# Attention whose phases are not separated by a common event

### Which function is being tuned?

```python
h = _layernorm(x) * (1 + ca) + sa
q, k, v = h @ Wq, h @ Wk, h @ Wv                # 16 heads of 8
w = l2norm(silu(causal_conv3(h @ wA @ wB)))
beta = 2 * sigmoid(h @ beta_w);  g = log_sigmoid(h @ g_w + g_b)
q, k = rmsnorm(q), rmsnorm(k)
L = where(tri_s, (w @ w.T) * beta, 0) + I       # a unit lower triangle for each head
A = solve_triangular(L, where(tri_s, w @ k.T, 0))
S = q @ k.T - where(tri, q @ w.T, 0) @ (beta * A)
P = softmax(where(tri, S * scale + G_i - G_j, -1e30))   # G = cumsum(g)
x = x + ga * ((P @ v) @ Wo)
# then: mixture of experts (top 4 of 16), and layer 1
```

### What was edited?

An event now adds the number of finished rounds, times its count, to the value waited for, so no semaphore is cleared between phases. `phase.n` is a Python number that each engine's code raises while it is written out; a front has had n rounds, a back n - 1, a routing n - 2. `go` and `started` are gone, the hardware loops are written out for each sample (dynamic slices become constant ones), and in place of the common start each engine waits for the events named in its `next_phase`. The clearing is left once, at the very end. Where PE reused a bank or tile behind the common start, it has waits of its own (`of_last`).

```diff
-    def __init__(self, sem, times=1):
-        self.sem, self.times = sem, times
+    def __init__(self, sem, times=1, rounds=None):
+        self.sem, self.times, self.rounds = sem, times, rounds
 
     def __call__(self, k=None):
-        return self.sem, self.times if k is None else k + 1
+        done = self.rounds() if self.rounds else 0
+        return self.sem, self.times * done + (self.times if k is None else k + 1)
+
+
+class Phase:
+
+
+    def __init__(self):
+        self.n = 0
+
+    def fronts(self):
+        return self.n
+
+    def backs(self):
+        return self.n - 1
+
+    def routes(self):
+        return self.n - 2
...
+        phase = Phase()
+
+        def of_front(name, n=1):
+            return ev(name, n, phase.fronts)
+
+        def of_back(name, n=1):
+            return ev(name, n, phase.backs)
...
+        def next_phase(engine, *needed):
+            for event in needed:
+                engine.wait_ge(*event())
+            phase.n += 1
+
+        def of_last(event, k=None):
+            sem, count = event(k)
+            return sem, count - event.times
...
-            def close():
-                sp.wait_ge(*started())
-                sp.wait_ge(*over())
-                for numbers in within:
-                    sp.sem_clear(numbers)
...
-            with sp.Fori(1, B - 1) as b:
-                gates(bass.ds(b, 1))
-                front()
-                constants(bass.ds(b - 1, 1))
-                close()
-            gates(B - 1)
-            constants(B - 2)
+
+            for n in range(1, B + 1):
+                next_phase(sp, *([e_out] if n >= 2 else []), *([V.into] if n >= 3 else [V.begun] if n == 2 else []))
+                sp.dma_start(gate_row[:, :], dram["s_gate0"][:, n - 1, :]).then_inc(e_gate.sem, 16)
+                if n < B:
+                    front()
+                constants(max(n - 2, 0))
...
-            def both(go_at, order, sample=None, **routing):
-                po.wait_ge(go.sem, go_at)
-                po.sem_inc(started.sem, 1)
-                weave(order['po'], b=back(), f=front(True), **routing)
-                po.wait_ge(*e_uU())
-                po.wait_ge(*e_uX())
-                po.wait_ge(*e_oi())
-                po.wait_ge(*e_qsm())
-                if routing:
-                    po.wait_ge(*R.sent(sample))
-                po.sem_inc(over.sem, 1)
-
-            both(2, ORDER)
-            with po.Fori(1, B - 1) as b:
-                both(b + 2, ORDER_ROUTE, b, r=route_pool(nc, po, R, V, hrows))
-            po.wait_ge(go.sem, B + 1)
-            po.sem_inc(started.sem, 1)
+            next_phase(po, e_uU, e_uX, e_tS)
+            weave(ORDER['po'], b=back(), f=front(True))
+            for n in range(2, B):
+                next_phase(po, e_uU, e_uX, e_tS, e_x, e_mulv)
+                weave(ORDER_ROUTE['po'], b=back(), f=front(True), r=route_pool(nc, po, R, V, hrows))
+            next_phase(po, e_uU, e_uX, e_tS, e_x, e_mulv)
 
             def blanks():
+                po.wait_ge(*of_last(e_m))
...
-            with act.Fori(1, B - 1) as b:
-                both(b + 2, ORDER_ROUTE, bass.ds(b + 1, 1), r=route_scalar(nc, act, ps, mods, R, V, bass.ds(b - 1, 1)))
-            act.wait_ge(go.sem, B + 1)
-            act.sem_inc(started.sem, 1)
-            weave(ORDER_END['act'], b=back(), r=route_scalar(nc, act, ps, mods, R, V, bass.ds(B - 2, 1)))
+            phase.n = 0
+            weave('', f=front(slice(0, 1), False))
+            next_phase(act, e_tokc)
+            weave(ORDER['act'], b=back(), f=front(slice(1, 2), True))
+            for n in range(2, B):
+                next_phase(act, e_tokc, e_oT)
+                weave(ORDER_ROUTE['act'], b=back(), f=front(slice(n, n + 1), True),
+                      r=route_scalar(nc, act, ps, mods, R, V, slice(n - 2, n - 1)))
+            next_phase(act, e_tokc, e_oT)
...
-            both(2, ORDER_BEGIN, 0, None, route_begin_vector(nc, ve, ps, R, V))
-            with ve.Fori(1, B - 1) as b:
-                both(b + 2, ORDER_ROUTE, b, b, route_vector(nc, ve, xs, ps, R, V, lambda t: bass.ds((b - 1) * NT + t, 1), rolled))
-            ve.wait_ge(go.sem, B + 1)
-            ve.sem_inc(started.sem, 1)
+            next_phase(ve, e_mc)
+            weave(ORDER_BEGIN['ve'], b=back(all_of(0), True), f=front(of_sample(1), True),
+                  r=route_begin_vector(nc, ve, ps, R, V))
+            for n in range(2, B):
+                next_phase(ve, e_mc, e_end, *([V.into] if n >= 3 else [V.begun]))
+                weave(ORDER_ROUTE['ve'], b=back(all_of(n - 1), True), f=front(of_sample(n), True, n - 1),
+                      r=route_vector(nc, ve, xs, ps, R, V, of_sample(n - 2), rolled))
+            next_phase(ve, e_mc, e_end, V.into)
...
                     if n >= 2:
                         pe.wait_ge(*e_kc(n - 2))
+                    else:
+                        pe.wait_ge(*of_last(e_mc))
+                        if phase.n >= 2:
+                            pe.wait_ge(*of_last(e_out))
                     for t in range(NT):
                         last = mm(ps[:, 4, 128 * t:128 * t + 128], mat(0, n)[:, t, :], Kr[:, n - 1, 128 * t:128 * t + 128],
...
-            pe.wait_ge(*e_m())
-            pe.sem_inc(over.sem, 1)
-
-            def both(go_at, order, routing, r):
-                pe.wait_ge(go.sem, go_at)
-                pe.sem_inc(started.sem, 1)
-                weave(order['pe'], b=back(), f=front(True, routing), r=r)
-                pe.wait_ge(*e_m())
-                pe.wait_ge(*e_y())
-                pe.sem_inc(over.sem, 1)
-
-            gaps = {"xT": e_yU(2), "back": e_yX(6), "log": e_yX(9), "count": e_yU(8), "turn": e_yX(16), "bias": e_yX(19)}
-            both(2, ORDER_BEGIN, False, itertools.chain(wait_for(pe, gaps["xT"]), route_begin_tensor(nc, pe, ps, R, V)))
-            with pe.Fori(1, B - 1) as b:
-                both(b + 2, ORDER_ROUTE, True, route_tensor(nc, pe, ps, cst, R, V, gaps))
-            pe.wait_ge(go.sem, B + 1)
-            pe.sem_inc(started.sem, 1)
+            next_phase(pe, e_m)
+            weave(ORDER_BEGIN['pe'], b=back(), f=front(True, False),
+                  r=itertools.chain(wait_for(pe, gaps()["xT"]), route_begin_tensor(nc, pe, ps, R, V)))
+            for n in range(2, B):
+                next_phase(pe, e_tail)
+                weave(ORDER_ROUTE['pe'], b=back(), f=front(True, True), r=route_tensor(nc, pe, ps, cst, R, V, gaps()))
+            next_phase(pe, e_tail)
             weave(ORDER_END['pe'], b=back(), w=warm(nc, ps[:, 3, 0:128], con("ident")), r=route_tensor(nc, pe, ps, cst, R, V))
...
-    def __init__(self, sem, at):
-        self.sem, self.at = sem, at
+    def __init__(self, sem, at, names, rounds):
+        self.sem, self.at, self.names, self.rounds = sem, at, names, rounds
 
     def __call__(self, k=-1):
-        return self.sem, self.at[k]
+        return self.sem, self.names * self.rounds() + self.at[k]
```

More of the change, by code:

```diff
@@ L235, in layer0_attention, with ev @@
         made = []
-        def ev(name, n=1):
+        def ev(name, n=1, rounds=None):
             made.append(ctx.enter_context(nc.semaphore("a_" + name)))
-            return Event(made[-1], n)
+            return Event(made[-1], n, rounds)
+        phase = Phase()
[3 more added lines that the diff above has]
+            return ev(name, n, phase.backs)
         def con(name):
@@ L331, in layer0_attention @@
         GROUPS = [range(n, n + LANES) for n in range(0, NJ - 4, LANES)] + [range(NJ - 4, NJ - 2), range(NJ - 2, NJ)]
[L333 to L348, removed]
-            ("diag", 2), ("pk", 7), ("kc", 7), ("pq", 7), ("qc", 7), ("pm", 7), ("tm", 7)))
-        e_kx, e_kxc = ev("kx", 2), ev("kxc", 2)
-        e_auxp, e_auxl, e_auxg, e_km, e_kxm = ev("auxp"), ev("auxl"), ev("auxg", 4), ev("km", 4), ev("kxm", 8)
@@ L352, in layer0_attention @@
[L352 to L365, removed]
+        setup, setup_pool = once(nc, "a_setup", 3), once(nc, "a_setup_pool", 7)
+        over = ev("over", 4)
+        e_stats, e_mv, e_lnv, e_rstd, e_xn = of_front("stats", NT), of_front("mv", NT), of_front("lnv"), of_front("rstd"), of_front("xn", NT)
@@ new lines, in layer0_attention @@
+        e_xT, e_hT, e_proj, e_uA = of_front("xT"), of_front("hT"), of_front("proj", 7), of_front("uA")
+        e_sq, e_sum, e_log, e_inv = of_front("sq", 3), of_front("sum", 3), of_front("log", 3), of_front("inv", 3)
+        e_conv, e_esig, e_silu, e_ebeta, e_beta = of_front("conv", 3), of_front("esig"), of_front("silu", 3), of_front("ebeta"), of_front("beta", 2)
+        e_q, e_k, e_v, e_w, e_bw = of_front("q"), of_front("k"), of_front("v"), of_front("w"), of_front("bw")
+        e_gy, e_gabs, e_gmin, e_gdec, e_gsp = of_front("gy"), of_front("gabs", 3), of_front("gmin"), of_front("gdec"), of_front("gsp", 4)
@@ new lines, in layer0_attention @@
+        e_gshift = of_front("gshift", 16 * 16)
+        e_tX0, e_pX0, e_yX0, e_uX0 = of_front("tX0"), of_front("pX0"), of_front("yX0"), of_front("uX0", 2)
```

(114 more changed lines are left out.)

9 lines of the change are left out of this document (removed).

### What did one profiled run look like?

How to read it: one execution, slowest core, us unless ns; L and a number is a source line. 1 busy time by engine, 2 the same in 40 slices (tenths; PEclk the granted TensorE clock), 3 DMA queues, 4 the chain that set the end, 5 groups by cost and what they waited for, 6 DMA issues and landing times. The chain is left out here.

```text
span 2313.1 us, 44343 instructions
## 1 busy us (share of the span) xinstructions
PE 2027.2 (88%) x16519; PEld 1358.2 (59%) x16519; DVE 1645.1 (71%) x3673; ACT 870.7 (38%) x1694; POOL 835.5 (36%) x871
## 2 busy tenths in 40 slices
PE   3798998888898898898899889989899998788885
PEld 2473564564465466456456456766799996344443
DVE  5868749948947947865884993541467766999986
ACT  1022233224233233223322422313265654886872
POOL 1522512632542541451263254130466653221211
PEclk7898999998898988888898998998999999899997
DMA  3000000000000000000000000030622223100000
GB/s 110 10 2 15 1 2 15 6 17 15 1 20 17 1 20 7 10 16 7 15 9 15 15 2 20 28 108 31 226 72 72 72 72 94 37 20 27 5 10 14
DMA packets 70190, 72.63 MB, mean 31 GB/s; under 512 B 12977, under 2 KB 58593, under 8 KB 69841
## 3 DMA queue, kind: packets, MB, share of 16 engines
q1 hardware_dynamic: 61296, 51.75, 7.5%
q0 software_dynamic: 8672, 17.91, 2.2%
HBM read 38.05 MB, written 27.43 MB: 28 GB/s over the span
## 5 line engine op out<-in xcount | busy, mean ns | idle before, releaser
L664 ACT ACTIVATE a_prep<-ps 128x1536 f32<-128x1536 f32 (+1 forms) x112 | 155.5, 1389 | 331.9 <-PE ps L1310 214.8
L905 DVE TENSOR_REDUCE a_mpart<-ps 128x4 f32<-128x512 f32 x320 | 199.4, 682 | 49.9 <-PE ps L1251 31.7
L1853 ACT ACTIVATE b_hid<-ps,b_stage 128x128 f32<-128x128 f32 x572 | 163.0, 367 | 140.1 <-PE ps L1968 140.1
L1838 POOL DMA_INDIRECT rows_y<-b_orow,b_target x143 | 164.7, 1152 | 118.5 <-DVE b_orow L1943 115.7
L462 POOL TENSOR_TENSOR a_X<-a_X,a_txy 128x480 f32<-128x480 f32 (+14 forms) x240 | 180.4, 768 | 63.4 <-DVE a_txy L855 62.0
L456 POOL TENSOR_TENSOR a_K<-a_K,a_yU 128x480 f32<-128x480 f32 (+14 forms) x120 | 83.5, 696 | 327.8 <-DVE a_yU L850 326.7
L1129 PE MATMUL ps<-a_txy,cst 128*128 128x480 f32 (+14 forms) x480 | 184.0, 490 | 11.8 <-DVE a_txy L837 11.1
L1968 PE MATMUL ps<-b_hTp,b_stage 128*128 128x128 f32 x1144 | 152.9, 277 | 0.0
L1977 PE MATMUL ps<-b_stage,b_hid 128*128 128x128 f32 x1144 | 151.5, 276 | 0.3 <-ACT b_hid L1853 0.3
L872 DVE TENSOR_TENSOR a_mats<-ps,cst 128x512 f32<-128x512 f32 x112 | 69.9, 684 | 110.6 <-PE ps L1158 110.6
L1968 PEld LDWEIGHTS ps<-b_hTp,b_stage 128*128 128x128 f32 x1144 | 140.7, 194 | 0.0
(11 more groups left out here) (467 smaller groups left out, 4523.6 us busy)
## 6 DMA issues: line engine op xcount, KB each, us to landing
b_hrow<-rows_h SPq DMA_DIRECT2D x143, 65.0 KB, 1.9
b_w<-in_wexp SPq DMA_DIRECT2D x16, 514.0 KB, 9.9
d_got<-rows_y SPq DMA_DIRECT2D x32, 256.0 KB, 3.9
rows_h<-a_txy SPq DMA_DIRECT2D x19, 325.0 KB, 3.7
rows_y<-b_orow,b_target POOLq DMA_INDIRECT x143, 2.4
out<-xs SPq DMA_DIRECT2D x8, 256.0 KB, 2.3
cst<-in_const SPq DMA_DIRECT2D x1, 1865.5 KB, 14.6
rows_h<-a_mats,r_slot POOLq DMA_INDIRECT x112
```

Source lines behind the costliest of these rows:

```text
L664: nc.scalar.activation(Pt[:, at:at + width, :], ps[:, 4:4 + width, :], ACT.Exp).then_inc(e_exp.sem, width)
L905: nc.vector.tensor_reduce(mpart[:, i, j, 4 * g:4 * g + 4], ps[:, 4 + n % 4, :].rearrange("p (r j) -> p r j", r=4), AX.X, ALU.max).then_inc ...
L1838: nc.gpsimd.indirect_dma_start(yrows, bass.IndirectOffsetOnAxis(target[:, p % DEEP:p % DEEP + 1], 0), orow[:, p % DEEP, :], None).then_inc ...
L1853: last = nc.scalar.activation(hid[:, p % 2, f, :], ps[:, p % 2, 128 * f:128 * f + 128], ACT.Gelu, bias=stage[:, p % 3, AT_B1 + f:AT_B1 + f ...
```

### What were the times without the change?

| what | before |
|---|---|
| median of 3 runs | 2305.66 us |
| the profiled execution | 2315.22 us, span 2313.1 us |
| PE busy | 2027.2 us (88%), 16519 matmuls |
| DVE busy | 1645.1 us (71%) |
| ACT busy | 870.7 us (38%) |
| POOL busy | 835.5 us (36%) |
| mean granted TensorE clock | 0.912 of full speed |
| attention of layer 0 | from about 27.6 us to 1610 us |

### Faster or slower?

Run time went down by 1.8%.

The changed kernel takes 2271.98 us (median of 10 runs, 2258.61 to 2279.90) beside 2313.69 us of the kernel before in the same comparison (2299.14 to 2325.43). The ratio is 0.9824, 95% interval 0.9792 to 0.9855: about 41 us less. Later it was timed once more, on another chip, as the reference of two experiments (median of 6 runs); there the ratio was 0.9893 (0.9845 to 0.9940), about 25 us. The two intervals only just overlap.

A forecast was written before the change was run, and what follows sets the result against it. The serial chain between PE and DVE at each sample's end, with nothing else running, was taken as the bound; 22 us at five boundaries plus 8.5 us at three others made 30.5 us, for 2275 us (2258 to 2292, 8 in 10).

The forecast's parts named there:

- the five with a jump back: Boundaries inside the loop: without the common start, 4.4 us less at each of five, 22 us.
- the third phase: At its start PE idles 2.08 us and then waits over 1 us more for POOL's copies; 3 us gained.
- the bounds from idle time: At a boundary inside the loop, DVE sets the lower bound of the gain and PE the upper: 3.5 to 5 us.
- the throttle: Some of the 30.5 us is PE clock regained behind the gaps, which the throttle may take back elsewhere; no size given.
- The first boundary: Start of the second phase: PE idles 2.42 us, then waits over 1 us more for POOL's copies; 3 us gained.
- The ninth phase: At its start PE idles 2.25 us, less than at boundaries with a jump back; 2.5 us gained.
- The rival: Six written-out passes find instructions late and stall, 8 us each, for 2323 us; given little chance.
- the boundaries forecast at 28 us: Five boundaries with a jump back, 22 us, and the starts of the second and third phases, 3 us each.

### Why the time fell, and where the forecast was right and wrong

**The main cause.** Each sample's attention ends in a serial tail, and before the change no engine could begin the next phase before all had reported, SyncE had cleared the events and given the start. From the start of DVE's gated output of one sample to the start of PE's first transposes of the next front it took 10.5 to 11.1 us at the six boundaries of the third to eighth phases; with each engine waiting only for what it needs it takes 6.6 us. That is 25.0 of the 43.1 us between the two profiled spans. A second trace of the changed kernel, on another chip, has the same stretches to 0.01 us, and with a common moment put back, without clearing, they grew by 12.9 us again; that kernel took 2283.01 us, ratio 0.9886 (0.9842 to 0.9931), which does not tell it from the changed one. The forecast had put 25 us on these six, and that step was right: 22 us on the five with a jump back, which gave 21.1, and 3 on the third phase, which gave 3.9.

**What in a boundary costs.** The forecast took the bounds from idle time, 3.5 us of DVE and 5 us of PE. The runs take the 4.2 us of each stretch apart otherwise. With only the loops written out, PE's idle time fell from 4.2 to 1.9 us and the stretch only from 10.7 to 10.2, on average. With the remaining idle time filled by matmuls whose result nobody reads, the clock behind it stayed at 1.00 and not 0.69, and the stretch was 7.8. With a common moment but no start given by SyncE and no clearing it was 7.5 where the clock held and 9.8 to 10.2 where it fell to 0.69. With POOL alone held until DVE's last addition it was 7.5 as well, and with PE, ACT and DVE alone waiting for one another it was 6.61 where the clock held, against 6.57 in the changed kernel. So, as differences between these kernels, some 0.5 us is the loop, 2.4 the half clock (1.2 GHz) behind the idle time, 0.4 SyncE's part and 0.9 POOL's late copies. That the three other engines meet costs nothing by itself. The half clock costs less where POOL is free: where the clock fell to 0.84 there, the stretch was 7.5 to 7.7. By the timed ratios POOL held alone costs 9 us (0.9932 beside the changed kernel's 0.9893; the intervals overlap).

The Trainium skill, "TensorE: Matmul & The Clock Gate", section "HAM oscillation — how this bites in real kernels", describes a kernel in which PE's waits for DMA bring the half clock back at every tile. These traces agree in part: the lower clock came behind waits of 1.55 us already, and with those only at some of the boundaries of one execution (three of six with all four engines joined, four of six with POOL free).

**Whether the half clock is a net cost is not settled.** The forecast said that the throttle may take some of it back. With the idle time filled, the six stretches were 14.4 us shorter in all, the work between them 15.8 us longer and the ninth phase 10.9 us shorter, in one execution of each kernel; the timed gain was about 6 us (ratios 0.9934 and 0.9961) with overlapping intervals. What decides where low clock falls within the phases was not tried.

**The first boundary** was forecast at 3 us and gave 4.5 (118.2 to 113.7 us from the first front to the second): a term sized too small. The forecast had counted PE's 2.42 us of idle time and over 1 us for POOL's copies, and not the half clock behind them: PE's first step product took 1.80 us there and 1.16 after the change. The third phase, taken at 3 us from the same kind of rows, has the lower clock behind it too (0.69 over 11 us, and 1.00 after). With POOL alone held, 3.6 of the 4.5 us were lost again.

**The ninth phase** was the step that failed. It was to give 2.5 us, because PE no longer idles 2.25 us at its start. It does not idle, and yet the phase took 170.1 us before and 172.9 after, and 179.6 in the second trace. The windows of after, then of the second trace (the clock is the third number from the end; before it was 0.92):

```profile
1397.10:1570.10 173.00, 162.01 (x1597) 118.02 (x1594) 63.48 (x157) 44.22 (x62) 30.79 (x30) 0.88 0.14 46
```

```profile
1397.80:1577.40 179.60, 168.30 (x1596) 123.58 (x1594) 63.26 (x157) 44.20 (x62) 30.65 (x30) 0.85 0.13 45
```

Same work, lower clock. What the boundary should give did come, and more: PE had begun its 400th matmul of the phase 36.3 us after DVE's gated output, and 40.4 us before the change. It was lost in the next 400, here before and after:

```profile
1479.80:1541.50 61.70, 55.65 (x406) 40.38 (x402) 35.55 (x92) 8.00 (x13) 22.64 (x23) 0.92 0.35 121
```

```profile
1433.40:1503.30 69.90, 63.82 (x408) 45.16 (x408) 36.66 (x94) 8.06 (x13) 23.75 (x24) 0.80 0.31 108
```

The forecast said that the throttle may take clock back elsewhere, and put nothing into the sum for it. That the change brought this loss is not shown: the kernel with only its loops written out, common start in place, took 73.1 us for the same 400 at a clock of 0.74, and 180.0 us for the phase. The phase lay between 169.1 and 180.0 us in all eleven traces.

**The start was missed altogether.** The forecast counted boundaries only and did not look at what held the first start. SyncE gave it after the first four of POOL's seven memsets; DVE began late and its four normalising operations then took 5.52 us beside POOL's two long memsets. After the change they take 1.23 us, beside two short ones and the first 0.25 us of a long one. The first front starts 8.2 us earlier. About 1.4 us of that lies ahead of the attention and is no part of the change (POOL's first memset at 24.98 and at 23.61 us). Holding DVE's first phase in the changed kernel until those four memsets were done brought back 7.1 us: front at 34.5 against 27.4, the four operations at 5.67 us. Giving the start earlier in the kernel before, and nothing else, brought 3.7 us, as the fourth operation then still took 3.74 us. This is shown in the traces; the timed ratios, 0.9898 beside the changed kernel's 0.9893 and 0.9966 (0.9917 to 1.0014) beside the kernel before, do not settle what it is worth in the whole.

The Trainium skill, "SBUF — State Buffer", section "Who interferes with whom", says that VectorE's copies, casts and scalar operations in their two-port modes and GpSimd lock each other out of a shared port pair for a whole instruction. The trace agrees, as the last two of the four operations are recorded with 3.61 and 3.42 us beside a memset of 3.65 us.

**The rival**, that the written-out passes find their instructions late (2323 us), did not happen: with the loops written out and nothing else the kernel was 9 us faster, ratio 0.9961 (0.9929 to 0.9993).

**The sum.** 30.5 us were forecast, 2275 us. Measured were 2271.98 us and 41 us (34 to 48), and about 25 us (14 to 36) on another chip. That the sum fell into the range was partly luck, as one term came out with the wrong sign and the second largest was absent: between the two traces the boundaries forecast at 28 us gave 29.5, the ninth phase gave -2.8 and not 2.5, and the start gave 8.2, 1.4 of it no part of the change. What is left, 4.5 us between the boundaries and 3.7 us behind the attention, is within what one kernel's executions may differ by: the seven stretches between the boundaries differ by 16 us among the eleven traces, and the part behind the attention took 699.9 to 704.0 us. Why the timed gain came out at 41 us once and at 25 the other time is open; the two intervals just overlap.

### What carries over to other kernels?

Price a common start by the time from the last result to the first dependent work, with the clock behind the gap, and not by the idle time of one engine: here 4.2 us of idle time fell to 1.9 and only 0.5 us came of it. Ask which engine has work that could run ahead of the others: holding that one (POOL, with its copies) cost 0.9 us at each boundary, and joining the other three cost nothing where the clock held. Ask also what holds the very first start: a wait that was meant for one engine's setup may hold all, and push operations into a neighbour's long memset. Where every run spreads with the granted clock, compare stretches that repeat to a tenth of a microsecond, and take the total only with the reference on the same chip.

### What did the runs show of the hardware that was not expected?

- An idle time of 1.55 us behind PE's last matmul, together with 0.7 to 1.1 us for POOL, was sometimes followed by half clock and sometimes not, in the same kernel: 0.69 or 1.00 over the next 11 us, 10.0 or 7.5 us to the next front. With POOL alone held PE idled 2.95 us in one piece, and the clock of the 11 us stayed at 1.00 there and fell to 0.69 one boundary earlier:

```profile
1041.50:1052.50 11.00, 8.05 (x48) 7.81 (x47) 7.13 (x26) 1.77 (x8) 7.89 (x7) 0.69 0.02 6
1229.20:1240.20 11.00, 8.05 (x66) 7.32 (x65) 8.99 (x28) 3.05 (x10) 7.96 (x7) 1.00 0.03 7
```

- The time of a run goes with its mean granted clock: of 31 runs of the kernel before on one chip the shortest took 2292.89 us (0.923) and the longest 2328.05 us (0.904), with the code unchanged.
- An fp32 operation of DVE on 128x128 elements, 0.3 us by itself (1.11 us for four in the eighth phase of the changed kernel, with POOL idle), took 3.61 us beside a memset of POOL of 3.65 us, as if it had waited for the whole instruction. Where it began 0.08 us ahead of the memset it took 0.33 us in six traces and 3.74 us in a seventh.
- A jump back cost PE some 2 us of idle time (4.15 to 4.35 against 1.9 to 2.4 without), and writing the loops out took only 0.4 to 0.7 us off the path to the next front, 0.4 us also at the one boundary without a jump back.
